# A graph layer on one core: the paired region is read in two parts, z before the residual, and one comparison per round of one-hots

## The chip, the cores and the metric

The kernel runs on 1 core of one Trainium2 chip. The time is the device time of one execution in microseconds (us); lower is better. TensorE does the matrix products, VectorE (DVE) and ScalarE (ACT) the element work, GpSimd (POOL) issues the indirect DMAs, and SyncE (SP) the plain ones.

## What is computed

There are 3125 nodes with 64 features and 53125 edges with 64 attributes each. src is the node that an edge's message is summed into, dst the node that the message reads. The weights are drawn larger than in a trained net; shapes do not change.

```python
h = relu(layernorm(x))                                   # 3125 x 64
msg = concat(h[dst], edge_attr)                          # 53125 x 128
m = relu(msg @ W1a.T + b1a) @ W1b.T + b1b                # 128 hidden, 64 out
agg = segment_sum(m, src, 3125) / max(count, 1)
z = relu(concat(h, agg) @ W2a.T + b2a) @ W2b.T + b2b
out = x + concat(z, h) @ Wr.T + br
```

## The kernel before, in words

**Edges in groups.** The edges come sorted by dst, 54 groups of 1024 lanes, two groups to a pair. For each group TensorE makes the hidden layer (line 1232) from the transposed edge attributes and a one-hot of dst over a window of projected nodes; ScalarE takes it through relu (line 1035).

**Buckets by src.** The sum goes by src, and src is in no order. Node n belongs to bucket n mod 25 and is row n div 25 of it (mark holds that row plus one). Every hidden row is scattered to a slot of its bucket's region in DRAM. VectorE and TensorE work out the slot numbers: `ranks_a` compares each lane's bucket number with all bucket numbers (line 637), TensorE counts, `ranks_b` makes `pos_i`. POOL then issues one indirect DMA for 128 rows (line 565): 8 for a group, 300 in all. A group in `ORDER` marked C is handled otherwise: a "perm" round puts its rows two by two into the paired region `pairs_dram`, with 4 indirect DMAs a group (line 548), 64 in all. There are 19 pairs marked O and 8 marked C. POOL takes all of these in the order of the groups.

**Phases.** The O pairs fall into phases of 5, 5, 5, 2, 1 and 1 pairs (`PAIRS`), each with its own region in `slots_dram`, of 4, 4, 4, 2, 1 and 1 tiles of 128 rows per bucket (`C`). The paired region has 3 tiles of 128 pairs per bucket (`CT`), which are 6 tiles of rows.

**Rounds.** A "sum" round loads the regions of up to three buckets into `rows` (line 455, SP, a ring of `RR` = 4 buffers), makes a one-hot of the mark for each tile (`hots`, line 771), multiplies one-hot by rows on TensorE (line 1252, up to 12 tiles, two passes each), and adds the result to `sums` (line 797). Other rounds: "h" makes the residual part of the output (lines 1282, 800), "z" the part of the second layer that comes from h (lines 1285, 803), 7 of each for 25 buckets by four; "ccount", "crank" and "perm" work for the paired region. All rounds share two PSUM banks in turn and come in one list, `rounds`; `after[g]` names those that follow group g. A planner writes it: two queues, the sums (a phase may begin `AFTER_PHASE` groups after its `END_GROUP`) and the node rounds, are emptied as `room` allows. Every engine walks the list in the same order. Phase 0 is summed after groups 16 to 31, phase 1 after 36 to 42, the paired region (index `CH`, 13 rounds of at most two buckets) after 43 to 49, phase 2 after 50 to 53; phases 3 and 4 are `left_over` behind the last group.

**Tail.** The rounds of the last phase (9 rounds) run in the closing loop with the mean, the second layer and the output; ahead of it stand 20 transposes that only keep TensorE at work (line 1323).

**Waits around the change.** VectorE makes a round's one-hots when its load has landed and round r - 2 is multiplied. `ranks_b` and `relu` wait for the scatters of four groups before, as there are four `pay` buffers. SP waits for all scatters of a phase ahead of its first load, and for the round four back; behind that wait stand the loads of later groups' dst and edges. POOL waits for `pos` and `rl` (O groups) or `posc` (C groups).

Of the kernel before, what the change touches and what calls it, by code (L numbers as in the profile page):

```python
# [21 lines left out]
def gnn_layer(nc, x_chunks, x, src_cols, dst, dst_blocks, dst_cols, edges_T, w_early, w_late, out):  # L22
    f32, i32, bf16 = mybir.dt.float32, mybir.dt.int32, mybir.dt.bfloat16
    ALU, ACT, AX = mybir.AluOpType, mybir.ActivationFunctionType, mybir.AxisListType
# [6 lines left out]
    E_REAL = 53125  # L31
    NB, BN = 25, 125
# [35 lines left out]
    END_GROUP = [2 * O_PAIRS[STARTS[ph + 1] - 1] + 2 for ph in range(NPH)] + [2 * C_PAIRS[-1] + 2]  # L68

    def expected(ph):  # L70
        edges = sum(min(E_REAL, EDGE0[i + 1]) - EDGE0[i] for i in O_PAIRS[STARTS[ph]:STARTS[ph + 1]])
# [22 lines left out]
    HR, PR = 2, 4  # L94
    MIDDLE = 127.5
    SCALE = 256
    TB = C + [2 * CT]

    X_PARTS = [(0, 2), (2, 9), (9, NB)]
    HALVES = [(0, 112), (112, BN)]  # L100
# [13 lines left out]
    for ph in sorted(range(NPH + 1), key=lambda ph: END_GROUP[ph] + AFTER_PHASE[ph]):  # L114
        m = min(512 // SW, TPR // TB[ph])
        for b0 in range(0, NB, m):
            sum_rounds.append(("sum", ph, b0, min(m, NB - b0)))
    tail_rounds = [v for v in sum_rounds if v[1] == NPH - 1]
# [9 lines left out]
    FIRST_BAD = 4 + 2 * NPH  # L128
    rounds = []
    after = [[] for _ in range(NG)]  # L130
    queues = [[v for v in sum_rounds if v[1] != NPH - 1], node_rounds]

    def ready(v, g):
        kind, ph = v[:2]
        return kind != "sum" or g >= END_GROUP[ph] + AFTER_PHASE[ph]

    room = 0
    for g in range(NG):
# [27 lines left out]
    first_round = [min(r for r, v in enumerate(rounds) if v[0] == "sum" and v[1] == ph) for ph in range(NPH + 1)]  # L166
    last_perm = [rounds.index(("perm", c, UNITS - 1, 0)) for c in range(len(C_GROUPS))]

    def last_touch(r):
# [4 lines left out]
    with ExitStack() as ctx:  # L174
# [152 lines left out]
        def slow_acc(b):  # L327
            return bank[0:BN, 4 + b // 7, (b % 7) * 65:(b % 7) * 65 + 65]

        def region(ph, b, m):  # L330
            if ph == CH:
                first = C_BEGIN + b * C_CAP
                return pairs_dram[first:first + m * C_CAP, :].rearrange("(v p t) w -> p v (t w)", p=128, t=CT)
            first = BEGIN[ph] + b * C[ph] * 128
            return slots_dram[first:first + m * C[ph] * 128, :].rearrange("(v p t) w -> p v (t w)", p=128, t=C[ph])
# [42 lines left out]
        def _(sp):  # L378
# [61 lines left out]
            load_dst(5)  # L440
            clear(0, 3)
            load_edges(5)
            def load_round(r):
                kind, ph, b0, m = rounds[r]
                if kind != "sum":
                    return
                if r == first_round[ph] and ph == CH:
                    for u in range(CR):
                        sp.wait_ge(s_sc2[u], chunk_scatters_of(u, len(C_GROUPS)))
                elif r == first_round[ph]:  # L450
                    for u in range(PB):
                        sp.wait_ge(s_sc[u], scatters_of(u, 2 * STARTS[ph + 1]))
                if sum_no[r] >= RR:
                    sp.wait_ge(S["ag"], round_of[sum_no[r] - RR] + 1)
                sp.dma_start(round_tiles(r), region(ph, b0, m)).then_inc(s_rows[sum_no[r] % RR], 16)

            loaded = 0
            for g in range(3, NG):
# [123 lines left out]
        def _(dve):  # L582
# [60 lines left out]
            def ranks_b(j):  # L643
                i = O_PAIRS[j]
                dve.wait_ge(S["rk"], j + 1)
                link(V.tensor_tensor(slot_t[:], RANK, eq_all[:, j % 2], ALU.mult))
                link(V.tensor_copy(row_carry[:], RANK_ALL[0:33, PK, :]))
                link(V.tensor_reduce(pos[:], slot_t[:], axis=AX.X, op=ALU.add))
                for v in (0, 1):
                    n = 2 * j + v  # L650
                    u = n % PB
                    if n >= PB:
                        dve.wait_ge(s_sc[u], scatters_of(u, n))
                    V.tensor_copy(pay[:, u, :, MARK], mark[:, 2 * i + v, :])  # L654
                    V.tensor_copy(pos_i[:, u, :], pos[:, v * K:(v + 1) * K]).then_inc(S["pos"], 1)
                if j == 0:
                    link(V.memset(two_rows[:], 0.0))
                    V.memset(two_rows[0:1, :], 1.0)
                    V.memset(two_rows[32:33, :], 1.0)
                if j == PAIRS_BEFORE_CLEAR - 1:  # L660
                    check_first_ranks()
                if j + 1 in STARTS:
# [68 lines left out]
            def take_chunk_ranks(r):  # L731
                kind, n, _, _ = rounds[r]
                W = bank[:, 4 + r % 2, 0:NB * (PK + 1)].rearrange("p (b t) -> p b t", t=PK + 1)
                dve.wait_ge(S["ag"], r + 1)
                link(V.tensor_copy(c_carry[:], W[0:33, :, PK]))
                V.scalar_tensor_tensor(picked[:], W[:, :, 0:PK], -MIDDLE, eq_c[:], ALU.add, ALU.mult).then_inc(S["tk"], 1)
                dve.wait_ge(S["tk"], taken_by[r])
                link(V.tensor_reduce(wx[:, 0, :], picked[:].rearrange("p b t -> p t b"), axis=AX.X, op=ALU.add))
                link(V.tensor_scalar(wx[:, 1, :], wx[:, 0, :], MAGIC * SCALE, -MAGIC * SCALE, ALU.add, ALU.add))
                link(V.tensor_tensor(slot_x[:, n % 2, :], wx[:, 0, :], wx[:, 1, :], ALU.subtract))  # L740
                link(V.scalar_tensor_tensor(dest_x[:, n % 2, :], slot_x[:, n % 2, :], SCALE / 2.0, wx[:, 1, :], ALU.mult, ALU.add))
                split_row(c_parts, c_carry, 2 * SCALE * SCALE, S["cw"])

            def take_unit(r):
# [704 lines left out]
```

## Time and profile before

| | us |
|---|---|
| median of 3 runs | 532.43 (529.04 to 533.17) |
| profiled execution | 532.17 |
| its span, first to last instruction | 530.5 |
| indirect DMAs in it, first start to last start | 14.05 to 484.99 |

The page gives for each engine how long it was busy, then the chain of work that ended last, then groups of instructions by source line with their count, busy time and mean. L565 is line 565 of the kernel above. "Idle before" is the time in which an engine waited ahead of an instruction, with what ended the wait; "issue" means that nothing in the profile held it. The sums below are made against the span, and the 1.7 us between it and the profiled execution's time are added at the end.

### The profile page before, as it was taken

The page shows a single profiled execution, that of the slowest core. Times are in us where ns is not written, and L with a number is a line of the kernel's source. Part 1 is how long each engine was busy: PE and PEld are TensorE (multiplying, and loading weights), DVE is VectorE, ACT ScalarE, POOL GpSimd, SP SyncE. Part 2 cuts the span into 40 slices and gives each one's busy share as a digit, 9 for nine tenths or more (in the row PEclk, how much of TensorE's full clock was granted, in tenths as well). Part 3 has the DMA queues.
Part 4 walks back from the last instruction along what each step waited for, and adds up shares of the span by engine and source line. Part 5 has one row for each costly group of instructions (what it writes and reads, how often), then busy time and mean ns, then how long its engine had stood idle before and what let it go on. Part 6 is the DMA issues. An engine that isn't in the chain of part 4 may idle for free.

```text
span 530.5 us, 9578 instructions
## 1 busy us (share of the span) xinstructions
PE 434.3 (82%) x3133; PEld 392.4 (74%) x3133; DVE 328.3 (62%) x1306; ACT 280.8 (53%) x524; POOL 363.0 (68%) x406
## 2 busy tenths in 40 slices
PE   6627579899999999898589799737989669887785
PEld 4426569878797888878489788737979669887674
DVE  7888253535656658555524657617968556878894
ACT  3344945775768686786646675453355542000074
POOL 4777777777677777777777777777777777775000
PEclk9877766987999998988888899977999797989999
DMA  7998994654949587888444969996999796667631
GB/s 182 308 347 217 302 276 124 204 152 115 293 131 296 149 262 233 251 256 263 154 131 131 341 202 346 330 343 213 344 357 337 252 317 211 215 207 225 160 86 49
DMA packets 62323, 123.48 MB, mean 233 GB/s; under 512 B 9369, under 2 KB 33374, under 8 KB 62270
## 3 DMA queue, kind: packets, MB, share of 16 engines
q1 hardware_dynamic: 49598, 91.25, 57.3%
q0 software_dynamic: 12672, 31.58, 18.0%
q8 instruction: 27, 0.44, 0.3%
q14 instruction: 26, 0.21, 0.1%
HBM read 71.53 MB, written 51.25 MB: 231 GB/s over the span
## 4 chain that ended last, share of the span: by engine, by line
POOL 45%; PE 21%; issue 18%; DMA 7%; DVE 6%; ACT 1%; SPq 0%; POOLq 0%; DVEq 0%
POOL slots_dram L565 35%; POOL pairs_dram L548 10%; PE bank L1252 7%; DMA slots_dram<-pay,pos_i 5%; PE bank L1232 4%; PE bank L1261 2%; PE bank L1282 2%; DMA rows<-slots_dram 2%; DVE oh L771 2%; PE bank L1204 1%; PE bank L1285 1%; PE bank L1351 1%; PE bank L1182 1%; PE bank L1343 1%; ACT sbar L1112 1%
## 5 line engine op out<-in xcount | busy, mean ns | idle before, releaser
L565 POOL DMA_INDIRECT slots_dram<-pay,pos_i x300 | 293.4, 978 | 98.7 <-issue 89.0
L1252 PE MATMUL bank<-rows,oh 128*125 128x130 f32 x1100 | 145.7, 293 | 44.0 <-DVE oh L771 43.7
L1252 PEld LDWEIGHTS bank<-rows,oh 128*125 128x125 f32 x1100 | 138.5, 203 | 49.5 <-issue 47.9
L1046 ACT ACTIVATE eo<-dstb,minus_lane 64x256 f32<-64x256 int32 x190 | 85.1, 494 | 76.0 <-DMA dstb<-in_dst 62.6
L1232 PE MATMUL bank<-pw,eo 128*128 128x128 f32 x856 | 119.6, 299 | 0.9 <-issue 0.7
L1232 PEld LDWEIGHTS bank<-pw,eo 128*128 128x128 f32 x856 | 113.4, 213 | 8.4 <-issue 8.2
L771 DVE TENSOR_SCALAR oh<-marks,rows 128x125 f32<-128x125 f32 x550 | 114.2, 293 | 7.4 <-DMA rows<-slots_dram 6.1
L548 POOL DMA_INDIRECT pairs_dram<-pay,pos_c x64 | 64.0, 1001 | 23.3 <-issue 18.0
L1261 PE MATMUL bank<-hid,xch 116*128 116x131 f32 (+1 forms) x512 | 67.5, 290 | 12.4 <-DVE xch L721 8.5
L1261 PEld LDWEIGHTS bank<-hid,xch 116*128 116x128 f32 (+1 forms) x512 | 64.4, 203 | 14.9 <-issue 9.8
L1051 ACT ACTIVATE eo<-eo,one 64x512 f32<-64x512 f32 x95 | 68.3, 719 | 3.1
L1035 ACT ACTIVATE pay<-bank 128x1024 f32<-128x1024 f32 (+1 forms) x37 | 37.3, 1007 | 37.0 <-PE bank L1232 36.6
L797 DVE TENSOR_TENSOR sums<-sums,bank 125x390 f32<-125x390 f32 (+2 forms) x58 | 29.0, 500 | 39.0 <-PE bank L1252 38.8
L748 DVE TENSOR_TENSOR pos_c<-pay,spare 128x4 int32<-128x4 f32 x16 | 2.6, 165 | 61.5 <-ACT pay L1058 61.5
L721 DVE TENSOR_SCALAR xch<-slot_no,slot_x 116x256 f32<-116x256 f32 x128 | 39.9, 377 | 0.0
L1058 ACT COPY pay<-bank 128x262 f32<-128x262 f32 x64 | 23.6, 378 | 28.1 <-PE bank L1261 27.1
L1035 ACT ACTIVATE hid<-bank 128x1024 f32<-128x1024 f32 x16 | 16.4, 1025 | 37.8 <-PE bank L1232 37.6
L1019 ACT COPY pw<-bank 64x512 f32<-64x512 f32 x54 | 31.0, 575 | 4.2 <-PE bank L1182 3.5
L1182 PE MATMUL bank<-we_in,hT 65*128 65x128 f32 x216 | 31.1, 291 | 0.5 <-issue 0.5
L1182 PEld LDWEIGHTS bank<-we_in,hT 65*128 65x128 f32 x216 | 28.9, 208 | 1.4 <-issue 0.9
L1112 ACT ACTIVATE sbar<-tot,cnt 125x128 f32<-125x128 f32 x25 | 8.3, 393 | 39.5 <-DVE cnt L913 39.4
L654 DVE COPY pay<-mark 128x8 f32<-128x8 f32 x38 | 7.2, 212 | 29.8 <-DMA slots_dram<-pay,pos_i 29.1
(196 smaller groups left out, 355.2 us busy)
## 6 DMA issues: line engine op xcount, KB each, us to landing
rows<-slots_dram SPq DMA_DIRECT2D x24, 864.0 KB, 6.7
dstb<-in_dst SPq DMA_DIRECT2D x54, 256.0 KB, 8.3
eo<-in_edges_T SPq DMA_DIRECT2D x54, 256.0 KB, 3.9
rows<-pairs_dram SPq DMA_DIRECT2D x12, 864.0 KB, 10.0
slots_dram<-zeros SPq DMA_DIRECT2D x9, 756.0 KB, 9.3
slots_dram<-pay,pos_i POOLq DMA_INDIRECT x300
rows<-slots_dram SPq DMA_DIRECT2D x8, 432.0 KB, 4.0
rows<-slots_dram SPq DMA_DIRECT2D x16, 216.0 KB, 3.0
```

What stands on the lines that cost most here:

```text
L548: pool.indirect_dma_start(out=pairs_dram[:, :], out_offset=bass.IndirectOffsetOnAxis(ap=pos_c[:, u, k:k + 1], axis=0), in_=pay2[:, u, k, : ...
L565: pool.indirect_dma_start(out=slots_dram[:, :], out_offset=bass.IndirectOffsetOnAxis(ap=pos_i[:, u, k:k + 1], axis=0), in_=pay[:, u, k, :] ...
L721: last = V.tensor_scalar(perm[:, n % PR, 256 * t:256 * t + 256], slot_no[0:TILE_A].rearrange("p h s -> p (h s)"), slot_x[0:TILE_A, c // 2 ...
L771: last = V.tensor_scalar(oh2[:, r % 2, t, :], marks[:], rows[:, sum_no[r] % RR, t, MARK:ONE], None, ALU.is_equal)
L1019: A.copy(pw[p, g % WB, :, :], bank[p, 7, :].rearrange("p (k h) -> p k h", h=HID)).then_inc(S["pc"], 1)
L1035: A.activation(target, bank[:, b:b + 2, :].rearrange("p b (k h) -> p (b k) h", h=HID)[:, 0:KT[g], :], ACT.Relu).then_inc(S["rl"], 1)
L1046: last = A.activation(eo[p, g % EB, a * HB:(a + 1) * HB], dstb[p, g % DB // 2, a * HB:(a + 1) * HB], ACT.Square, bias=minus_lane[p, g // 2 ...
L1051: A.activation(e, e, ACT.Relu, scale=-1.0, bias=one[p, :]).then_inc(S["oha"], 1)
L1182: last = T.matmul(bank[:, 7, c * HID:(c + 1) * HID], hT_all[:, n0:n0 + 2 * WS], we_in[0:D + 1, :], start=True, stop=True, skip_group_check ...
L1232: last = T.matmul(bank[:, 2 * (g % 2) + k // 4, (k % 4) * HID:(k % 4 + 1) * HID], eo[:, u, k * 128:(k + 1) * 128], pw[:, g % WB, a, :], st ...
L1252: last = T.matmul(o[0:BN, v * SW:(v + 1) * SW], oh2[:, r % 2, n, :], rows[:, sum_no[r] % RR, n, 0:SW], start=(t == 0), stop=(t == TB[ph] - ...
L1261: last = T.matmul(o[:, side * HW:(side + 1) * HW], perm[0:n, perm_no[r] % PR, 256 * t + 128 * side:256 * t + 128 * side + 128], hid[0:n, c ...
```

## The change

The paired region is read in two reads instead of one. A read is (phase, first tile, tiles, pairs that must be in): `READS` replaces the phases in the planner. Its first tile of 128 pairs per bucket is read when five of the eight C pairs are in, four groups after the fifth (from group 30 on), in 9 rounds of three buckets and 6 tiles of rows; the other two tiles are read when all eight are in, in 9 rounds of three buckets and 12 tiles. The first tile is now 128 successive pairs of a bucket and not every third. One more check on the device, `check_early`, makes sure that each bucket's first tile is full by then. By the planner's rules the first tile's rounds follow groups 32, 35 and 36, phase 1's follow 39 to 43, the other two tiles' 44 to 48; from phase 2 on nothing moves.

The seven z rounds come ahead of the seven h rounds.

`hots` makes all one-hots of a round with one TENSOR_TENSOR in place of one TENSOR_SCALAR per tile.

```diff
+    READS = [(ph, 0, C[ph], PAIRS[ph]) for ph in range(NPH)]
+    READS = READS[:-1] + [(CH, 0, 1, 5), (CH, 1, CT - 1, len(C_PAIRS))] + READS[-1:]
+    NREADS = len(READS)
+    EARLY = [n for n, (ph, t0, nt, pairs) in enumerate(READS) if pairs < (len(C_PAIRS) if ph == CH else PAIRS[ph])]
...
-    TB = C + [2 * CT]
+    TB = [2 * nt if ph == CH else nt for ph, t0, nt, pairs in READS]
+    END_GROUP = [2 * C_PAIRS[pairs - 1] + 2 if ph == CH else 2 * O_PAIRS[STARTS[ph] + pairs - 1] + 2 for ph, t0, nt, pairs in READS]
...
-    AFTER_PHASE = [4, 4, 4, 2, 1, 0, 4]
+    AFTER_READ = [4, 4, 4, 2, 1, 4, 4, 0]
...
     node_rounds = [("check", 0, 0, 0)]
+    node_rounds += [("z", 0, b, min(Z_BUCKETS, NB - b)) for b in range(0, NB, Z_BUCKETS)]
     node_rounds += [("h", 0, b, min(H_BUCKETS, NB - b)) for b in range(0, NB, H_BUCKETS)]
-    node_rounds += [("z", 0, b, min(Z_BUCKETS, NB - b)) for b in range(0, NB, Z_BUCKETS)]
...
+                per = pairs_dram[first:first + m * C_CAP, :].rearrange("(v s) w -> v s w", s=C_CAP)
...
+            return per[:, t0 * 128:(t0 + nt) * 128, :].rearrange("v (p t) w -> p v (t w)", t=nt)
...
-                if r == first_round[ph] and ph == CH:
+                if r == first_round[n] and ph == CH:
                     for u in range(CR):
-                        sp.wait_ge(s_sc2[u], chunk_scatters_of(u, len(C_GROUPS)))
+                        sp.wait_ge(s_sc2[u], chunk_scatters_of(u, 2 * pairs))
...
-                for t in range(m * TB[ph]):
-                    last = V.tensor_scalar(oh2[:, r % 2, t, :], marks[:], rows[:, sum_no[r] % RR, t, MARK:ONE], None, ALU.is_equal)
-                last.then_inc(S["oh2"], 1)
+                n = m * TB[ph]
+                V.tensor_tensor(oh2[:, r % 2, 0:n, :], marks[:].unsqueeze(1).to_broadcast((128, n, BN)),
+                                rows[:, sum_no[r] % RR, 0:n, MARK:ONE].to_broadcast((128, n, BN)), ALU.is_equal).then_inc(S["oh2"], 1)
...
+            def check_early(n, row, first, unit):
+                at = EARLY_BAD + EARLY.index(n)
+                link(V.tensor_tensor(region_fill[:, 0:NB], row, first, ALU.subtract))
+                link(V.tensor_reduce(bad[:, at:at + 1], region_fill[:, 0:NB], axis=AX.X, op=ALU.min))
+                link(V.tensor_scalar(bad[:, at:at + 1], bad[:, at:at + 1], unit * (upto_tile(n) - 0.5), None, ALU.is_lt))
```

## Rows read from the trace of the kernel before

**Rows 1.** The page: busy time of the engines; the chain by engine.

```profile
PE 434.3 (82%) x3133; PEld 392.4 (74%) x3133; DVE 328.3 (62%) x1306; ACT 280.8 (53%) x524; POOL 363.0 (68%) x406
...
POOL 45%; PE 21%; issue 18%; DMA 7%; DVE 6%; ACT 1%; SPq 0%; POOLq 0%; DVEq 0%
```

**Rows 2.** Waits of POOL: line <- releaser: us in all, times, longest us.

```profile
POOL slots_dram L565 <- issue: 89.0, 292, 0.3
...
POOL pairs_dram L548 <- DVE pos_c L748: 5.3, 5, 2.7
```

**Rows 3.** Timeline of POOL: start us, us, engine line op out<-in [idle before].

```profile
14.05 1.13 POOL L565 DMA_INDIRECT slots_dram<-pay,pos_i  x1 [7.58 <-ACT pay L1063]
...
136.80 1.45 POOL L548 DMA_INDIRECT pairs_dram<-pay,pos_c  x1 [2.69 <-DVE pos_c L748]
...
484.99 0.95 POOL L565 DMA_INDIRECT slots_dram<-pay,pos_i  x1 [0.30 <-issue]
```

**Rows 4.** Timeline of SP at 497 us: the last phase's first load.

```profile
497.04 0.36 SPq L455 DMA_DIRECT2D rows<-slots_dram  x1
```

**Rows 5.** Timeline from 425 us: the one-hots of one full round.

```profile
435.11 2.49 DVE L771 TENSOR_SCALAR oh<-marks,rows 128x125 f32<-128x125 f32 x12
```

**Rows 6.** Lines: count, ns min/median/max, first and last start, forms.

```profile
L637 DVE TENSOR_TENSOR eq<-srcq,bucket_row x19: 573/584/593, 7.5 to 443.8; 128x416 bf16<-128x416 f32 x19
...
L610 DVE TENSOR_TENSOR xch<-xch,stat x3: 293/624/1224, 5.8 to 32.4; 125x128 f32<-125x128 f32 x1, 125x448 f32<-125x448 f32 x1, 125x1024 f32<-125x1024 f32 x1
...
L797 DVE TENSOR_TENSOR sums<-sums,bank x58: 277/554/562, 148.5 to 500.5; 125x390 f32<-125x390 f32 x40, 125x260 f32<-125x260 f32 x12, 125x130 f32<-125x130 f32 x6
```

**Rows 7.** Timeline, 24 to 36 us: two-operand instructions and scatters.

```profile
27.96 1.22 DVE L596 TENSOR_TENSOR xch<-xs,stat 125x1024 f32<-125x1024 f32 x1
...
28.26 1.76 POOL L565 DMA_INDIRECT slots_dram<-pay,pos_i  x1 [0.30 <-issue]
...
32.37 1.22 DVE L610 TENSOR_TENSOR xch<-xch,stat 125x1024 f32<-125x1024 f32 x1
...
32.85 1.57 POOL L565 DMA_INDIRECT slots_dram<-pay,pos_i  x1 [0.30 <-issue]
```

**Rows 8.** Timeline near 103 and 443 us: L637 and the scatters.

```profile
103.40 1.45 POOL L548 DMA_INDIRECT pairs_dram<-pay,pos_c  x1 [1.47 <-DVE pos_c L748]
103.43 0.58 DVE L637 TENSOR_TENSOR eq<-srcq,bucket_row 128x416 bf16<-128x416 f32 x1
...
443.69 0.96 POOL L565 DMA_INDIRECT slots_dram<-pay,pos_i  x1 [0.31 <-issue]
443.79 0.58 DVE L637 TENSOR_TENSOR eq<-srcq,bucket_row 128x416 bf16<-128x416 f32 x1
```

**Rows 9.** Timeline of POOL: first and last of 54 scatters under L771.

```profile
144.88 1.03 POOL L565 DMA_INDIRECT slots_dram<-pay,pos_i  x1 [0.30 <-issue]
...
482.39 1.04 POOL L565 DMA_INDIRECT slots_dram<-pay,pos_i  x1 [0.30 <-issue]
```

**Rows 10.** Chain that ended last, in time: start us, us, what.

```profile
76.84 2.13 PE bank L1282 x8
...
116.18 3.97 PE bank L1285 x4
...
428.30 5.59 DMA slots_dram<-pay,pos_i
...
478.79 4.75 DMA rows<-slots_dram
...
499.75 2.18 PE bank L1323 x20
```

**Rows 11.** Lines, columns as in Rows 6: taking h and z.

```profile
L800 DVE TENSOR_TENSOR xr<-xr,bank x7: 221/421/422, 81.0 to 116.2; 125x256 f32<-125x256 f32 x6, 125x64 f32<-125x64 f32 x1
...
L803 DVE TENSOR_SCALAR zh<-bank,z_bias x7: 342/730/739, 118.4 to 234.2; 128x500 f32<-128x500 f32 x6, 128x125 f32<-128x125 f32 x1
```

**Rows 12.** The page, costliest groups: busy us, mean ns | idle before.

```profile
L565 POOL DMA_INDIRECT slots_dram<-pay,pos_i x300 | 293.4, 978 | 98.7 <-issue 89.0
```

More of the change, by code:

```diff
@@ L67, in gnn_layer, with expected @@
     FIRST_GROUP = [2 * O_PAIRS[STARTS[ph]] for ph in range(NPH)] + [NG]
-    END_GROUP = [2 * O_PAIRS[STARTS[ph + 1] - 1] + 2 for ph in range(NPH)] + [2 * C_PAIRS[-1] + 2]
-    def expected(ph):
-        edges = sum(min(E_REAL, EDGE0[i + 1]) - EDGE0[i] for i in O_PAIRS[STARTS[ph]:STARTS[ph + 1]])
+    def expected(ph, pairs=None):
+        upto = STARTS[ph + 1] if pairs is None else STARTS[ph] + pairs
+        edges = sum(min(E_REAL, EDGE0[i + 1]) - EDGE0[i] for i in O_PAIRS[STARTS[ph]:upto])
         return edges / NB
@@ L96, in gnn_layer, with upto_tile @@
     SCALE = 256
-    TB = C + [2 * CT]
+    READS = [(ph, 0, C[ph], PAIRS[ph]) for ph in range(NPH)]
+    READS = READS[:-1] + [(CH, 0, 1, 5), (CH, 1, CT - 1, len(C_PAIRS))] + READS[-1:]
+    NREADS = len(READS)
+    EARLY = [n for n, (ph, t0, nt, pairs) in enumerate(READS) if pairs < (len(C_PAIRS) if ph == CH else PAIRS[ph])]
+    def upto_tile(n):
+        return 128 * (READS[n][1] + READS[n][2])
+    for n in EARLY:
+        ph, _, _, pairs = READS[n]
+        if ph == CH:
+            u = UNITS * 2 * pairs
+            assert upto_tile(n) <= u * (UNIT / NB / 2 + 0.25) - 4.4 * math.sqrt(u * (UNIT / NB / 4 + 0.0625))
+        else:
+            assert upto_tile(n) <= min(LEAST[ph], expected(ph, pairs) - 4.4 * math.sqrt(expected(ph, pairs)))
+    TB = [2 * nt if ph == CH else nt for ph, t0, nt, pairs in READS]
+    END_GROUP = [2 * C_PAIRS[pairs - 1] + 2 if ph == CH else 2 * O_PAIRS[STARTS[ph] + pairs - 1] + 2 for ph, t0, nt, pairs in READS]
     X_PARTS = [(0, 2), (2, 9), (9, NB)]
@@ L110, in gnn_layer @@
     Z_BUCKETS, H_BUCKETS = 4, 4
-    AFTER_PHASE = [4, 4, 4, 2, 1, 0, 4]
+    AFTER_READ = [4, 4, 4, 2, 1, 4, 4, 0]
     sum_rounds = []
-    for ph in sorted(range(NPH + 1), key=lambda ph: END_GROUP[ph] + AFTER_PHASE[ph]):
-        m = min(512 // SW, TPR // TB[ph])
+    for n in sorted(range(NREADS), key=lambda n: END_GROUP[n] + AFTER_READ[n]):
+        m = min(512 // SW, TPR // TB[n])
         for b0 in range(0, NB, m):
-            sum_rounds.append(("sum", ph, b0, min(m, NB - b0)))
-    tail_rounds = [v for v in sum_rounds if v[1] == NPH - 1]
+            sum_rounds.append(("sum", n, b0, min(m, NB - b0)))
+    tail_rounds = [v for v in sum_rounds if v[1] == NREADS - 1]
     node_rounds = [("check", 0, 0, 0)]
+    node_rounds += [("z", 0, b, min(Z_BUCKETS, NB - b)) for b in range(0, NB, Z_BUCKETS)]
     node_rounds += [("h", 0, b, min(H_BUCKETS, NB - b)) for b in range(0, NB, H_BUCKETS)]
-    node_rounds += [("z", 0, b, min(Z_BUCKETS, NB - b)) for b in range(0, NB, Z_BUCKETS)]
     def matmuls(v):
@@ L127, in gnn_layer @@
     ROUNDS_FROM, FULL_FROM, EARLY_SHARE, SHARE, C_SHARE, MOST = 7, 10, 10, 23, -8, 32
-    FIRST_BAD = 4 + 2 * NPH
+    EARLY_BAD = 4 + 2 * NPH
+    FIRST_BAD = EARLY_BAD + len(EARLY)
     rounds = []
     after = [[] for _ in range(NG)]
-    queues = [[v for v in sum_rounds if v[1] != NPH - 1], node_rounds]
+    queues = [[v for v in sum_rounds if v[1] != NREADS - 1], node_rounds]
     def ready(v, g):
         kind, ph = v[:2]
-        return kind != "sum" or g >= END_GROUP[ph] + AFTER_PHASE[ph]
+        return kind != "sum" or g >= END_GROUP[ph] + AFTER_READ[ph]
     room = 0
@@ L165, in gnn_layer @@
     round_of = {n: r for r, n in sum_no.items()}
-    first_round = [min(r for r, v in enumerate(rounds) if v[0] == "sum" and v[1] == ph) for ph in range(NPH + 1)]
+    first_round = [min(r for r, v in enumerate(rounds) if v[0] == "sum" and v[1] == n) for n in range(NREADS)]
     last_perm = [rounds.index(("perm", c, UNITS - 1, 0)) for c in range(len(C_GROUPS))]
@@ L328, in slow_acc, with region @@
             return bank[0:BN, 4 + b // 7, (b % 7) * 65:(b % 7) * 65 + 65]
-        def region(ph, b, m):
+        def region(n, b, m):
+            ph, t0, nt, _ = READS[n]
             if ph == CH:
                 first = C_BEGIN + b * C_CAP
-                return pairs_dram[first:first + m * C_CAP, :].rearrange("(v p t) w -> p v (t w)", p=128, t=CT)
-            first = BEGIN[ph] + b * C[ph] * 128
-            return slots_dram[first:first + m * C[ph] * 128, :].rearrange("(v p t) w -> p v (t w)", p=128, t=C[ph])
+                per = pairs_dram[first:first + m * C_CAP, :].rearrange("(v s) w -> v s w", s=C_CAP)
+            else:
+                first = BEGIN[ph] + b * C[ph] * 128
+                per = slots_dram[first:first + m * C[ph] * 128, :].rearrange("(v s) w -> v s w", s=C[ph] * 128)
+            return per[:, t0 * 128:(t0 + nt) * 128, :].rearrange("v (p t) w -> p v (t w)", t=nt)
         def round_tiles(r):
@@ L443, in load_round @@
             def load_round(r):
-                kind, ph, b0, m = rounds[r]
+                kind, n, b0, m = rounds[r]
                 if kind != "sum":
                     return
-                if r == first_round[ph] and ph == CH:
+                ph, _, _, pairs = READS[n]
+                if r == first_round[n] and ph == CH:
                     for u in range(CR):
-                        sp.wait_ge(s_sc2[u], chunk_scatters_of(u, len(C_GROUPS)))
-                elif r == first_round[ph]:
+                        sp.wait_ge(s_sc2[u], chunk_scatters_of(u, 2 * pairs))
+                elif r == first_round[n]:
                     for u in range(PB):
-                        sp.wait_ge(s_sc[u], scatters_of(u, 2 * STARTS[ph + 1]))
+                        sp.wait_ge(s_sc[u], scatters_of(u, 2 * (STARTS[ph] + pairs)))
                 if sum_no[r] >= RR:
                     sp.wait_ge(S["ag"], round_of[sum_no[r] - RR] + 1)
-                sp.dma_start(round_tiles(r), region(ph, b0, m)).then_inc(s_rows[sum_no[r] % RR], 16)
+                sp.dma_start(round_tiles(r), region(n, b0, m)).then_inc(s_rows[sum_no[r] % RR], 16)
             loaded = 0
@@ L661, in ranks_b @@
                     check_first_ranks()
+                for n in EARLY:
+                    ph, _, _, pairs = READS[n]
+                    if ph != CH and j == STARTS[ph] + pairs - 1:
+                        check_early(n, row_carry[0:1, 0:NB], base[:, ph, 0:NB], 1.0)
                 if j + 1 in STARTS:
@@ L741, in take_chunk_ranks @@
                 link(V.scalar_tensor_tensor(dest_x[:, n % 2, :], slot_x[:, n % 2, :], SCALE / 2.0, wx[:, 1, :], ALU.mult, ALU.add))
+                for m in EARLY:
+                    ph, _, _, pairs = READS[m]
+                    if ph == CH and n == pairs - 1:
+                        check_early(m, c_carry[0:1, :], c_first[0:1, :], float(SCALE))
                 split_row(c_parts, c_carry, 2 * SCALE * SCALE, S["cw"])
```

## Prediction

> **What bounds the kernel now.** Read the page's busy shares and its chain first. TensorE is busiest by busy time, yet the chain that ended last runs mostly through POOL [rows 1]. The waits view says why: before 292 of the 300 scatters into slots_dram POOL waits for nothing but its own next issue, 0.3 us each; once it works, its only wait for another engine that matters is for pos_c, 5.3 us in all and 2.7 at most [rows 2], and the longest of these ends at 136.80 [rows 3]. The timeline of POOL shows the pace: one indirect DMA takes 0.96 us, the gap before it is 0.30, so one starts every 1.26 us, from 14.05 to 484.99, and the last one ends at 485.94 [rows 3]. 364 x 1.26 us is 459 of those 472 us. So until 485.94 the kernel is as long as POOL's list of scatters, and anything that lengthens a scatter lengthens the kernel. Behind it stands a tail: the SP timeline shows the first load of the last phase (source line 455) going out at 497.04 [rows 4], 11.1 us after the last scatter ended, because the rounds of phases 3 and 4 are still being worked off; from that load to the end of the span are 530.46 - 497.04 = 33.4 us.
>
> **The comparison.** A round's one-hots are now up to 12 TENSOR_SCALAR (L771) in a row, 2.49 us for 12 [rows 5]; the change makes them one TENSOR_TENSOR over 12 x 125 = 1500 elements, both inputs in SBUF and both broadcast. The trace has this very form: L637, an is_equal of two broadcast f32 SBUF operands, takes 0.584 us for 416 elements, and L610, a TENSOR_TENSOR of two SBUF operands, 1.224 us for 1024 [rows 6]. That is 0.64 us for 608 elements, 1.05 ns each, so 1500 elements take 1.224 + 476 x 0.00105 = 1.72 us, 750 take 0.94, 500 take 0.67, 375 take 0.54. For VectorE that is a gain, 2.49 - 1.72 = 0.77 us per full round.
>
> What it does to POOL is the step that decides. Compare end times. L596 (two SBUF inputs) ends at 27.96 + 1.22 = 29.18; the scatter that began inside it, at 28.26, takes 1.76 instead of 0.96 and ends at 30.02, 0.84 later. L610 ends at 33.59, the scatter begun inside it ends at 34.42: 0.83 later [rows 7]. L637 ends at 104.01, the scatter beside it at 104.85: 0.84 later; there the scatter had begun 0.03 before the comparison. One that began 0.10 before another L637 was left alone at 0.96 [rows 8]. So a scatter that starts while such an instruction runs (or up to about 0.05 before it) stands still until it ends, and then needs its last 0.83 us. As an undisturbed one takes 0.96, the delay is what is left of the comparison at the scatter's start, less 0.13.
>
> By the Trainium skill (SBUF — State Buffer, section Who interferes with whom), a VectorE instruction with two SBUF inputs shares a read port with a GpSimd instruction that reads SBUF, and whichever starts second is fully blocked. The trace agrees, with the 0.83 to 0.84 us above, and an indirect DMA reads its row numbers (pos_i, pos_c) from SBUF.
>
> Now the sum. A scatter starts every 1.26 us. A comparison of 1.72 us is longer than that, so it always catches one and only one: the delay lies between 1.72 + 0.05 - 0.13 = 1.64 and 1.64 - 1.26 = 0.38, mean 1.01. A shorter one catches a scatter only sometimes; with d = its length + 0.05 - 0.13 the mean is d x d / (2 x 1.26): 0.29 for 750 elements (d 0.86), 0.14 for 500, 0.08 for 375. Counting rounds from the planner's rules (25 buckets, at most 3 per round and 12 tiles): phases 0, 1, 2 and the rest of the paired region have 8 rounds of 12 tiles and one of 4 each; the paired region's first tile and phase 3 have 8 of 6 and one of 2; phase 4 has 8 of 3. All run while POOL scatters. That is 32 x 1.01 = 32.3, 16 x 0.29 = 4.6, 4 x 0.14 = 0.6, 8 x 0.08 = 0.6: 38.1 us in all.
>
> Against it stands what the old form costs POOL: 54 of the scatters that start under an L771 take 1.00 to 1.07 instead of 0.96 (the first and the last in [rows 9]), 0.07 on average, 3.8 us. Gone. So POOL ends 34.3 us later, at 520.2. Bounds: 32 x 0.38 for the long ones alone, 12 us, if every start came late in its comparison; 32 x 1.64, 52 us, if every one came early. Starts and rounds have no common beat that I can see in the rows, so I take the mean; chance alone moves it by about 2 us, a common beat by some 9.
>
> **The tail.** With POOL slower, the rounds of phases 3 and 4 no longer queue up behind it. From the point where phase 2's rounds begin (435.11) about 50 us of scatters remain, and the delays add 11; VectorE's and TensorE's rounds of phases 2 to 4 meanwhile get shorter, not longer. So the last phase's load waits only for the last scatter to land: between 0 and 4.6 us after it ends (5.59 from start to landing in the chain at 428.30, with DMA busier than at the end [rows 10]). I take 2.5 instead of 11.1: 8.6 us won back. The 33.4 us of the tail are taken to stay, but for about 1 us: the 20 transposes that stand before its first round now (L1323, 2.18 us [rows 10]) fall into the wait. The cover of those transposes is that wait; were it gone, the 1 us would stay where it is.
>
> **The early read.** It moves 50 of the paired region's 150 tiles to groups 32 to 36, phase 1's rounds to two or three groups later, and leaves phases 2 to 5 where they were. It turns 13 rounds into 18: five loads more on SP and five additions (L797), some 0.55 us each [rows 6], 2.8 us on VectorE, which is busy 62% [rows 1]; three instructions of a check come once. All of it is hidden behind POOL, which runs four groups behind the other engines; with that cover gone it would cost the 2.8 us. SP's new wait, for ten groups of pair scatters, stands in front of later dst and edge loads; those are issued up to three groups ahead, and the scatters waited for lie some seven groups back, so I put it at 0. Bytes stay the same.
>
> **z before h.** A round of h over four buckets costs TensorE 2.1 us (8 matmuls at 76.84), two rounds of z 4.0 (4 at 116.18) [rows 10]: no difference. z costs VectorE 0.73 where h costs 0.42 [rows 11]. Five rounds swapped before 137 us: +1.6 us at most on the way to POOL's pos_c waits, or -3.8 if a kinder order removes those waits (5.3 less five ordinary gaps of 0.3 [rows 2]). Taken as 0.
>
> **Sum.** 530.5 + 34.3 - 8.6 - 1 = 555.2 of span. The profiled execution took 532.17, 1.7 over its span: 556.9. It lies 0.3 below the median of the runs, 532.43. I say 557.0, a ratio of 1.046.
>
> **Rivals.** *Not held.* The comparison doesn't stop a scatter. POOL ends 3.8 earlier. VectorE saves 0.77 twice in phase 2 and about 0.1 to 0.15 in each of 18 rounds of phases 3 and 4, which wait for loads too (4.75 us in the chain at 478.79 [rows 10]): 4 in all. With 1 in the tail, 532.4 - 8.8 = 523.6, faster. It decides if the indirect DMAs under a comparison stay at 0.96. Against it stand the four scatters of [rows 7, 8], one of them left alone because it began first: 0.06. The Trainium skill (SBUF — State Buffer, Who interferes with whom) also tells of a probe in which a tensor_tensor did not stall DMA; the rows here show the opposite for indirect DMAs, with 0.49 to 0.80 us of delay. *Half as long.* The comparison runs at two elements per cycle, 0.94 for 1500 elements: 32 x 0.29 plus little, +10 - 3.8 on POOL, -9.6 behind it: about 529, within 1%. L637, in the same form, speaks against it: 0.03. *A common beat.* Rounds come in pairs, the second comparison some 0.5 us after the first. A blocked scatter ends 0.83 after the first comparison and the next starts at 1.13, 0.6 into the second: delay 1.72 - 0.6 - 0.13 = 1.0, the mean again. But where TensorE paces rounds the second may start 1.2 or more after the first, and either catch a start at its very beginning (1.6) or one a full cycle later (0.4). At 0.5 on average POOL loses 16 us less: 541. At 1.5 it loses 16 more: 573. 0.05 each beyond the range below.
>
> **How the numbers follow.** My forecast within the range, 0.81; above it 0.05; slower but below it 0.05; half as long 0.03; not held 0.06. The low end is a mean delay of 0.7 with a short landing (556.9 - 10 - 2), 545; the high end is 1.3 with a late landing, 568. Slower by over 1% (the least that a measurement of this kernel can tell from no change): 0.81 + 0.05 + 0.05 = 0.91; within 1% 0.03; faster 0.06.
>
> **What would show it.** Right: the mean of L565 rises from 0.978 us [rows 12] to about 1.08; scatters of 1.3 to 2.6 us, each ending 0.83 after a comparison; one comparison of 12 tiles near 1.72; POOL's last scatter near 520; the last phase's first load 1 to 5 us behind it instead of 11. Wrong: scatters at 0.96 under the comparisons (not held), a comparison below 1 us (half as long), or POOL idle on pos_c or a hidden layer in mid-kernel, which would mean that SP's new wait or the extra rounds reach it.

## The result, and the profile after

| | before | after |
|---|---|---|
| median of 10 runs, us | 531.76 (527.90 to 539.28) | 554.50 (548.46 to 559.24) |
| profiled execution / its span, us | 532.17 / 530.5 | 554.64 / 552.9 |
| last indirect DMA ends | 485.94 | 513.67 |
| the last phase's first load, after that | 11.1 | 5.96 |
| from that load to the end | 33.4 | 33.3 |

The ratio is 1.042 (95% interval 1.038 to 1.047): slower, where 557.0 us in a range of 545 to 568 had been forecast.

The page of the changed kernel, busy time and chain by engine, then the groups that answer to [rows 1, 12] (L589 is what L565 was, L572 what L548 was, L803 what L771 was):

```profile
PE 434.4 (79%) x3133; PEld 393.0 (71%) x3133; DVE 302.0 (55%) x836; ACT 280.1 (51%) x524; POOL 391.6 (71%) x406
...
POOL 42%; PE 23%; issue 15%; DMA 9%; DVE 7%; ACT 2%; SPq 0%; POOLq 0%; DVEq 0%; ACTq 0%
...
L589 POOL DMA_INDIRECT slots_dram<-pay,pos_i x300 | 315.3, 1051 | 98.7 <-issue 88.7
...
L803 DVE TENSOR_TENSOR oh<-marks,rows 128x1500 f32<-128x1500 f32 (+4 forms) x72 | 82.7, 1150 | 14.7 <-DMA rows<-slots_dram 11.2
L572 POOL DMA_INDIRECT pairs_dram<-pay,pos_c x64 | 70.6, 1103 | 22.5 <-issue 18.9
```

VectorE is busy for 26 us less than before, TensorE as long as before, and POOL's busy time has grown by 28.6 us with the same 364 indirect DMAs. POOL's waits have not grown (compare [rows 2]); its waits in the changed kernel:

```profile
POOL slots_dram L589 <- issue: 88.7, 291, 0.3
...
POOL pairs_dram L572 <- DVE pos_c L780: 3.6, 2, 2.7
```

So POOL doesn't wait longer, its instructions take longer. The timeline of the changed kernel (start, us, engine, line) at two neighbouring comparisons shows how, and below them the last scatter and the last phase's first load, which answer to [rows 3, 4]:

```profile
479.30 1.72 DVE L803 TENSOR_TENSOR oh<-marks,rows 128x1500 f32<-128x1500 f32 x1
...
480.04 1.82 POOL L589 DMA_INDIRECT slots_dram<-pay,pos_i  x1 [0.30 <-issue]
...
481.41 1.71 DVE L803 TENSOR_TENSOR oh<-marks,rows 128x1500 f32<-128x1500 f32 x1
...
482.17 1.78 POOL L589 DMA_INDIRECT slots_dram<-pay,pos_i  x1 [0.30 <-issue]
...
512.47 1.20 POOL L589 DMA_INDIRECT slots_dram<-pay,pos_i  x1 [0.30 <-issue]
...
519.63 0.36 SPq L479 DMA_DIRECT2D rows<-slots_dram  x1
```

The first comparison ends at 481.02, the scatter that began inside it at 481.86, 0.84 later; the second pair gives 483.12 and 483.95, 0.83. All 32 comparisons of 12 tiles (1.71 to 1.77 us) caught exactly one scatter each and lengthened it by 0.37 to 1.54 us, 0.89 on average, 28.5 in all; the 40 shorter ones add 3.3. Against these 31.8 us stand 3.7 that the old form had cost (54 scatters that start under an L771 in the kernel before); delays under other instructions are 0.3 us more in this execution. So the 364 durations sum to 357.47 us before and 385.95 after, 28.5 more, and the gaps between them to 0.8 less. POOL ends 27.7 us later. The comparisons are not held in turn: 21 of the 32 began while a scatter was already running, and they took no longer (1.71 to 1.72 us) than the others. The tail gives 5.1 + 0.2 back: 530.46 + 27.7 - 5.3 = 552.9.

### The profile page after: what moved, and what is told of

Same layout as the page of the kernel before. It is cut to its first block, busy times and chain, and to the rows that moved or that the text cites. A ratio compares the mean times of both kernels' runs of the same rounds, so it can differ in the third digit from the quotient of the medians.

```text
span 552.9 us, 9131 instructions
## 1 busy us (share of the span) xinstructions
PE 434.4 (79%) x3133; PEld 393.0 (71%) x3133; DVE 302.0 (55%) x836; ACT 280.1 (51%) x524; POOL 391.6 (71%) x406
## 4 chain that ended last, share of the span: by engine, by line
POOL 42%; PE 23%; issue 15%; DMA 9%; DVE 7%; ACT 2%; SPq 0%; POOLq 0%; DVEq 0%; ACTq 0%
POOL slots_dram L589 31%; POOL pairs_dram L572 11%; PE bank L1290 7%; PE bank L1270 5%; DMA slots_dram<-pay,pos_i 4%; DMA dstb<-in_dst 2%; PE bank L1299 2%; PE bank L1323 2%; DMA rows<-slots_dram 2%; PE bank L1242 2%; DVE oh L803 1%; PE bank L1220 1%; PE bank L1320 1%; PE bank L1389 1%; PE bank L1381 1%
## 5 line engine op out<-in xcount | busy, mean ns | idle before, releaser
L589 POOL DMA_INDIRECT slots_dram<-pay,pos_i x300 | 315.3, 1051 | 98.7 <-issue 88.7
L1290 PE MATMUL bank<-rows,oh 128*125 128x130 f32 x1100 | 150.0, 299 | 61.1 <-DVE oh L803 60.7
L1290 PEld LDWEIGHTS bank<-rows,oh 128*125 128x125 f32 x1100 | 142.8, 209 | 66.8 <-issue 65.8
L1270 PE MATMUL bank<-pw,eo 128*128 128x128 f32 x856 | 116.5, 294 | 1.2 <-issue 0.7
L1270 PEld LDWEIGHTS bank<-pw,eo 128*128 128x128 f32 x856 | 110.6, 209 | 6.7 <-issue 6.7
L803 DVE TENSOR_TENSOR oh<-marks,rows 128x1500 f32<-128x1500 f32 (+4 forms) x72 | 82.7, 1150 | 14.7 <-DMA rows<-slots_dram 11.2
L572 POOL DMA_INDIRECT pairs_dram<-pay,pos_c x64 | 70.6, 1103 | 22.5 <-issue 18.9
L829 DVE TENSOR_TENSOR sums<-sums,bank 125x390 f32<-125x390 f32 (+1 forms) x63 | 33.3, 528 | 60.5 <-PE bank L1290 60.2
L1096 ACT COPY pay<-bank 128x262 f32<-128x262 f32 x64 | 23.6, 378 | 27.9 <-PE bank L1299 27.7
```

The lines of the kernel that those rows point to most:

```text
L572: pool.indirect_dma_start(out=pairs_dram[:, :], out_offset=bass.IndirectOffsetOnAxis(ap=pos_c[:, u, k:k + 1], axis=0), in_=pay2[:, u, k, : ...
L589: pool.indirect_dma_start(out=slots_dram[:, :], out_offset=bass.IndirectOffsetOnAxis(ap=pos_i[:, u, k:k + 1], axis=0), in_=pay[:, u, k, :] ...
L803: V.tensor_tensor(oh2[:, r % 2, 0:n, :], marks[:].unsqueeze(1).to_broadcast((128, n, BN)), rows[:, sum_no[r] % RR, 0:n, MARK:ONE].to_broad ...
L829: V.tensor_tensor(sums[:, b0:b0 + m, :], sums[:, b0:b0 + m, :], summed(r), ALU.add).then_inc(S["tk"], 1)
L1270: last = T.matmul(bank[:, 2 * (g % 2) + k // 4, (k % 4) * HID:(k % 4 + 1) * HID], eo[:, u, k * 128:(k + 1) * 128], pw[:, g % WB, a, :], st ...
L1290: last = T.matmul(o[0:BN, v * SW:(v + 1) * SW], oh2[:, r % 2, n, :], rows[:, sum_no[r] % RR, n, 0:SW], start=(t == 0), stop=(t == TB[ph] - ...
```

## The experiments

Each ratio is to runs of the kernel before on the same chip, whose median is 531 us in all of them.

### Which part costs

**The comparison alone**, in the kernel before:

```diff
-                for t in range(m * TB[ph]):
-                    last = V.tensor_scalar(oh2[:, r % 2, t, :], marks[:], rows[...], None, ALU.is_equal)
+                V.tensor_tensor(oh2[:, r % 2, 0:n, :], marks[...], rows[...], ALU.is_equal)
```

> The kernel before with the one comparison per round alone. Theory: 36 comparisons of 12 tiles, each catching one scatter for 0.9 us, and 8 of 6 tiles at 0.2: POOL ends some 30 us later, near 516, and the time is 551 to 559, ratio 1.035 to 1.05. Rival (the early read or the order costs the time): 528 to 534.

554.5 us, ratio 1.042 (1.034 to 1.050). Its page:

```profile
L565 POOL DMA_INDIRECT slots_dram<-pay,pos_i x300 | 315.7, 1052 | 98.8 <-issue 89.9
...
L548 POOL DMA_INDIRECT pairs_dram<-pay,pos_c x64 | 70.0, 1093 | 23.3 <-issue 18.3
```

One part of the change has the whole of its cost. The last indirect DMA ends at 514.22, their durations sum to 385.7.

**The rest of it**: the changed kernel with one TENSOR_SCALAR per tile, as before (the diff above the other way round).

> The changed kernel with a round's one-hots made as before, one TENSOR_SCALAR per tile; the early read and the order of z and h stay changed. Theory (the comparison holds the scatters): no scatter stands still under a one-hot, POOL's last scatter ends near 486 us as before, the time is 532, ratio 0.99 to 1.01. Rival (the early read, its wait on SP or the order of z and h costs the time): near 554, ratio 1.03 or more.

544.6 us, ratio 1.027 (1.018 to 1.035): a miss. Without the comparison it should have come back to 532; instead the rest costs 13 us by itself, though beside the comparison it seemed to cost nothing. The scatters are as short as before (sum 359.4), but POOL waits elsewhere; its waits in this run:

```profile
POOL pairs_dram L572 <- DVE pos_c L780: 14.7, 7, 4.0
```

**No hold, all else kept**: the changed kernel, with marks read from PSUM. A copy of marks' first 63 columns stands in free columns of the two banks of the rounds; the first instruction compares it with the rows, the second does the other 62 columns by the same copy plus 63.

```diff
-                V.tensor_tensor(oh2[:, r % 2, 0:n, :], marks[...], rows[...], ALU.is_equal)
+                V.tensor_tensor(oh2[:, r % 2, 0:n, 0:63], near[...], seen[...], ALU.is_equal)
+                V.scalar_tensor_tensor(oh2[:, r % 2, 0:n, 63:BN], seen[...], -63.0, near[:, 0:BN - 63][...], ALU.add, ALU.is_equal)
```

> The changed kernel with the row marks read from PSUM instead of SBUF, so that the comparison has one SBUF input; it is made in two instructions of 63 and 62 columns over all tiles of the round, together as many elements as before. Theory (two SBUF inputs hold the scatter): scatters stay at 0.96 us under the comparisons, POOL ends near 482, the time is 520 to 529. Rival (any long VectorE instruction holds POOL, however it reads): one scatter caught per instruction of 0.9 us, POOL ends above 495, the time is above 538.

534.1 us, ratio 1.006 (1.001 to 1.010). The timeline of this run, at one round of 12 tiles:

```profile
467.22 0.94 DVE L807 TENSOR_TENSOR oh<-bank,rows 128x756 f32<-128x756 f32 x1
...
467.39 0.96 POOL L589 DMA_INDIRECT slots_dram<-pay,pos_i  x1 [0.32 <-issue]
...
468.08 0.92 DVE L809 SCALAR_TENSOR_TENSOR oh<-rows,bank 128x744 f32<-128x744 f32 x1
...
468.66 0.96 POOL L589 DMA_INDIRECT slots_dram<-pay,pos_i  x1 [0.30 <-issue]
```

The scatters that start inside the comparisons take 0.96 us: with one operand in PSUM nothing is held. The shorter pieces are not the reason: a two-operand comparison of 750 elements takes the same 0.94 us, and in the changed kernel 7 of its 16 held a scatter, for up to 0.64 us. That it was both operands lying in SBUF, and not VectorE's being busy, is thereby shown, and 20 of the 23 us are back. By the Trainium skill (SBUF — State Buffer, Who interferes with whom), a VectorE instruction with at most one SBUF input, outside the two-port modes, does not contend with GpSimd; the trace agrees, 0.96 us beside 1.82. The time still lies above the expected range, because the early read costs here too (14.4 us of waits on pos_c; without it the time is 525.5, see below).

**The dose**: the changed kernel, comparisons in pieces of three tiles.

```diff
+                for t in range(0, n, 3):
+                    e = min(n, t + 3)
+                    last = V.tensor_tensor(oh2[:, r % 2, t:e, :], marks[...], rows[:, ..., t:e, MARK:ONE][...], ALU.is_equal)
```

> The changed kernel with the comparison cut into pieces of 3 tiles (375 elements, 0.54 us each); the elements compared are the same. Theory (a scatter is held from its start to the end of the one comparison that it starts in, so the delay goes with the square of a piece's length): 0.06 to 0.08 us per piece, 128 + 32 + 16 + 8 pieces, 11 to 15 us in all on POOL in place of the measured 32; POOL ends near 497, the time is 533 to 542. Rival (POOL loses in proportion to the time that two-input comparisons run): the loss stays at 30 us, 552 to 557.

541.9 us, ratio 1.020 (1.012 to 1.027). The pieces, and the scatters' mean, from the page of this run:

```profile
L589 POOL DMA_INDIRECT slots_dram<-pay,pos_i x300 | 301.1, 1004 | 98.7 <-issue 89.3
...
L805 DVE TENSOR_TENSOR oh<-marks,rows 128x375 f32<-128x375 f32 (+1 forms) x188 | 90.6, 535 | 13.5 <-DMA rows<-slots_dram 11.5
```

More busy time in two-operand comparisons (90.6 us, 82.7 in the changed kernel), but 11.6 us of delay instead of 31.8: 180 pieces caught 58 scatters. So it isn't the busy time that costs, but its length in one piece, as the prediction's d x d law has it (it gives 0.08 per piece, measured 0.064). The time of this run holds more than that delay: three waits of POOL on pos_c, 7.7 us together, stand behind 290 us, where the changed kernel has none.

### What the early read costs

**The early read alone**: the kernel before plus the two reads of the paired region (one line of the edit is shown; what belongs to the reads in the change comes with it).

```diff
+    READS = READS[:-1] + [(CH, 0, 1, 5), (CH, 1, CT - 1, len(C_PAIRS))] + READS[-1:]
```

> The early read alone: per-tile one-hots and the residual's rounds ahead of z's, as before; only the paired region's first tile is read after five pairs. Theory E (the early read's rounds make pos_c late, about 10 us of POOL's idle time on pos_c between 290 and 335 us, as with the per-tile one-hots in the changed kernel, 544.6): 540 to 548 us, ScalarE idle more than 10 us once on dstb near 276 us. Rival Z (it was the order of z and the residual): 529 to 534 us and no wait on dstb over 5 us.

543.2 us, ratio 1.025 (1.019 to 1.030). The timeline of this run, SP, ScalarE and POOL:

```profile
246.67 21.53 SPq L479 DMA_DIRECT2D rows<-pairs_dram  x4
...
273.65 0.91 ACT L1084 ACTIVATE eo<-dstb,minus_lane 64x256 f32<-64x256 int32 x2 [14.69 <-DMA dstb<-in_dst]
...
324.81 0.96 POOL L572 DMA_INDIRECT pairs_dram<-pay,pos_c  x1 [3.48 <-DVE pos_c L780]
332.26 1.05 POOL L572 DMA_INDIRECT pairs_dram<-pay,pos_c  x1 [2.70 <-DVE pos_c L780]
```

Read downwards: the planner puts four of the first tile's rounds after group 32, in a ring of four buffers, so SP must see the first of the two rounds that follow group 31 done before the third load goes out. It waits 19.2 us for that, and the four loads take 21.5. Four more after group 36 take 16.25 us from 289.67 on. The dst loads of later groups stand behind these; ScalarE waits 14.7 us for one, the copies that the paired scatters need come late, and POOL waits for pos_c: four waits of 2.6 to 3.5 us after 285 us. Its gaps sum to 125.2 us, before 114.4.

**Only the order on SP**: as above, but the loads of a group's rounds one group later, behind the next dst and edge loads.

```diff
-                for r in after[g - 1]:
+                for r in after[g - 2]:
                     load_round(r)
```

> The early read alone, as in the run beside it, but SP issues the loads of a group's rounds one group later, so that one more group's dst and edge loads are issued ahead of them; TensorE's order of rounds is the same. Theory Q (four loads in one group, in a ring of four buffers, hold SP's queue and with it the dst loads behind them): ScalarE's long idle time on dstb goes or shrinks below 8 us, POOL's idle time on pos_c after 290 us falls from about 11 us to under 5, 530 to 538 us. Rival R (five more rounds of TensorE and VectorE make pos_c late): 540 to 547 us, POOL's idle time on pos_c unchanged.

568.0 us, ratio 1.071 (1.065 to 1.076), far outside both expectations. VectorE's waits in this run:

```profile
DVE oh L803 <- DMA rows<-slots_dram: 49.4, 17, 10.8
...
DVE oh L803 <- DMA rows<-pairs_dram: 17.8, 9, 6.1
```

The wait changed its place. ScalarE's longest idle time on dstb did fall, to 11.6 us, but every round's load now comes late, VectorE waits 67 us for rows (6.8 before), and POOL waits for pos_c from 167 us on. So this run doesn't separate the two theories: it moved all the rounds, not the crowded ones alone.

**Only the crowding**: the early read alone, but at most two of the first tile's rounds after a group.

```diff
+            most = 2 if queue and queue[0][0] == "sum" and queue[0][1] in EARLY else 9
-            while queue and ready(queue[0], g) and room >= matmuls(queue[0]):
+            while queue and ready(queue[0], g) and room >= matmuls(queue[0]) and most > 0:
                 room -= matmuls(queue[0])
+                most -= 1
```

> The early read alone, but no group takes more than two of the first tile's rounds (four in two of the groups as the change has it). Theory Q: the second load of a group then waits for a round that lies a group or two further back, SP is held for less time; ScalarE's idle time on dstb shrinks below 10 us and the time is 530 to 539 us. Rival R (it is the number of rounds, not their crowding): 540 to 547 us.

532.6 us, ratio 1.004 (1.000 to 1.008). The timeline of this run (L481 is the load, L574 the paired scatter):

```profile
239.41 2.70 SPq L481 DMA_DIRECT2D rows<-slots_dram  x2
...
270.61 1.02 ACT L1075 ACTIVATE hid<-bank 128x1024 f32<-128x1024 f32 x1 [9.83 <-PE bank L1272]
...
276.45 1.12 SPq L481 DMA_DIRECT2D rows<-pairs_dram  x2
...
322.28 1.06 POOL L574 DMA_INDIRECT pairs_dram<-pay,pos_c  x1 [2.87 <-DVE pos_c L782]
```

The rounds are as many as with the early read alone; only their crowding is gone. Two loads of one group now take 2.7 us at most up to 320 us, and SP's longest wait for a round is 8.0 us there (ahead of a load at 299.03), not 19.2. From 240 to 330 us ScalarE waits 1.9 us for dst, against 27.5 with the crowding and 4.9 in the kernel before; its long wait is for TensorE, as it was before (9.92 us at 272.15). POOL's gaps sum to 116.6. That the 11 us came from the crowding is shown by the times; that they went by way of SP's ring and the dst loads behind it is read from the two traces.

**The same in the whole change**: the changed kernel with that cap of two.

> The changed kernel whole, but no group takes more than two of the first tile's rounds. Theory M (the two costs don't add: while the comparisons hold POOL back by over 20 us, the crowded loads of SP cost nothing, so taking their crowding away brings nothing): 550 to 557 us, no idle time of POOL on pos_c after 290 us, sum of the scatters' times about 386 us as in the changed kernel. Rival S (the costs add, and the crowding is part of the 23 us): 540 to 546 us.

551.3 us, ratio 1.036 (1.027 to 1.044), which overlaps the changed kernel's 1.042 (1.038 to 1.047). POOL in this run:

```profile
POOL slots_dram L591 <- issue: 89.9, 295, 0.3
...
POOL pairs_dram L574 <- DVE pos_c L782: 6.1, 3, 2.7
```

The two long ones among its waits on pos_c end by 140 us, as before the change [rows 3], and the durations sum to 384.5. Taking the crowding away saved 11 us where it stood alone and 3 by the medians here, no difference that the intervals can tell. The POOL timelines suggest why. When the indirect DMA of a given number starts, and by how much later than before:

```
no.   before   early read alone   comparison alone   changed kernel
201   275.4        +0.4               +8.2              +6.7
221   301.4        +4.9               +8.9              +6.6
241   326.9       +10.6              +11.1              +8.5
361   481.1       +10.8              +28.2             +26.9
```

At 300 us, where pos_c would come late, the comparisons have already put POOL 7 to 9 us behind: it arrives after pos_c does (SP's hold is also shorter there, 15.6 us in place of 21.5). ScalarE still waits for dst, 14.4 us until 268.73, but none of it reaches POOL. The two costs share the same slack, and the larger one is what is seen.

**z ahead of the residual alone**, in the kernel before (the two lines of node_rounds swapped).

> The kernel before with z's rounds ahead of the residual's, nothing else. Theory (both kinds of rounds take one place in each group, so their order moves no time): 529 to 534 us. Rival (the order makes ScalarE or VectorE late on one of POOL's inputs): 536 us or more, or a new idle time of POOL on pos_c or pay over 3 us.

533.4 us, ratio 1.005 (1.001 to 1.009). Nothing new stands in POOL's waits:

```profile
POOL pairs_dram L548 <- DVE pos_c L748: 1.5, 1, 1.5
```

It is slower by 0.1 to 0.9%, and no place for it is known: the profiled execution is the fastest of this run's ten (528.96 us), and POOL ends in it 1.0 us earlier than before; with the early read and TENSOR_SCALARs (544.6 and 543.2 us) it makes no difference that can be told.

### The tail

**Rounds ahead of the pay wait**: the changed kernel, where VectorE takes the even group's rounds of the last two pairs before `ranks_b`, not after.

```diff
+                swapped = i >= NP - 2
+                if swapped:
+                    rounds_after(2 * i)
                 if j is not None:
                     ranks_b(j)
...
-                rounds_after(2 * i)
+                if not swapped:
+                    rounds_after(2 * i)
```

> The changed kernel, but in the last two pairs of groups VectorE takes the rounds of the even group before it waits for the pay buffers, not after. Theory W (the last phase's first load came 6 us after the last scatter, not 2.5, because VectorE stood at its waits for pay buffers, 8.13 and 6.05 us, with rounds queued behind them): VectorE's idle time at the copy into pay shrinks below 2 us in these pairs, the first load comes 2 to 3.5 us after the last scatter's end, and the time is 550 to 552.5, 2 to 4 us less than the changed kernel's 554.5. Rival (TensorE's rounds at the lower clock hold the backlog): the load stays 5 to 6 us behind, 553 to 556 us.

550.3 us, ratio 1.035 (1.027 to 1.043). First the changed kernel itself: VectorE's timeline at the copies into pay, then the chain in time (start, us, what), then a table by stretch (busy us of PE, PEld, DVE, ACT, POOL; granted clock; DMA share; GB/s):

```profile
453.42 0.17 DVE L678 COPY pay<-mark 128x8 f32<-128x8 f32 x1 [8.13 <-DMA slots_dram<-pay,pos_i]
...
478.20 0.25 DVE L678 COPY pay<-mark 128x8 f32<-128x8 f32 x1 [6.05 <-DMA slots_dram<-pay,pos_i]
```

```profile
472.46 5.71 DMA slots_dram<-pay,pos_i
...
481.17 8.39 PE bank L1290 x48
...
490.46 5.33 PE bank L1290 x48
```

```profile
480.00:489.50 9.50, 8.33 (x49) 8.36 (x50) 5.32 (x5) 0.00 (x0) 7.93 (x6) 0.63 0.26 79
490.00:496.00 6.00, 6.00 (x57) 6.00 (x56) 3.16 (x5) 0.60 (x1) 4.71 (x5) 1.00 0.64 189
```

VectorE stands for 8.1 and 6.1 us until old scatters have landed and their buffers are free. Behind it stand rounds whose rows are there. TensorE runs dry meanwhile (6.91 us idle before 481.17), and its next 48 matmuls take 8.39 us at a mean granted clock of 0.63 (1.00 is 2.4 GHz, 0.50 would be the lower level, 1.2), where 48 take 5.33 at 1.00. With the rounds first, the timeline reads:

```profile
478.14 0.17 DVE L678 COPY pay<-mark 128x8 f32<-128x8 f32 x1 [1.35 <-DMA slots_dram<-pay,pos_i]
...
515.13 0.95 POOL L589 DMA_INDIRECT slots_dram<-pay,pos_i  x1 [0.30 <-issue]
...
517.46 0.36 SPq L479 DMA_DIRECT2D rows<-slots_dram  x1
```

The last phase's first load goes out 1.4 us after the last scatter's end instead of 6.0 (one wait of 5.74 us for pay remains, at 459 us). The place is shown; that the whole time falls by 4.2 us is less sure, as the intervals overlap.

### Versions that beat both

**z first and marks in PSUM, without the early read** (kernel before with the two edits above).

> The kernel before with z's rounds ahead of the residual's and with a round's one-hots by two comparisons that read marks from PSUM (no early read). Theory: the scatters neither stand still nor does pos_c come late, so POOL ends at about its time of before or up to 4 us earlier (482 to 487 us), and the tail gains what VectorE no longer queues up, 2 to 6 us: 520 to 529 us. Rival (the tail's backlog is held by the order in which VectorE waits for pay buffers, whatever a comparison costs): 529 to 533 us.

525.5 us, ratio 0.990 (0.986 to 0.994). Page and timeline:

```profile
L565 POOL DMA_INDIRECT slots_dram<-pay,pos_i x300 | 289.8, 966 | 98.4 <-issue 88.7
```

```profile
481.52 0.95 POOL L565 DMA_INDIRECT slots_dram<-pay,pos_i  x1 [0.30 <-issue]
...
489.89 0.36 SPq L455 DMA_DIRECT2D rows<-slots_dram  x1
```

POOL ends 3.5 us earlier than before, since no one-hot holds a scatter any more (the durations sum to 353.1), and the tail's load comes 7.4 us behind it instead of 11.1.

**The same with the rounds ahead of the pay wait.**

> The kernel of the fourth run before this (z's rounds first, marks read from PSUM, no early read; 525.5 us), with the rounds of the last two pairs' even groups ahead of the waits for pay buffers. Theory W: it gains what of the tail's delay VectorE's wait still makes there: 521 to 525 us. Rival (with POOL at its full pace VectorE no longer stands at these waits, so nothing is won): 525 to 528 us.

521.3 us, ratio 0.983 (0.975 to 0.990), the fastest kernel of this study. Timeline:

```profile
477.89 0.96 POOL L565 DMA_INDIRECT slots_dram<-pay,pos_i  x1 [0.30 <-issue]
...
483.12 0.36 SPq L455 DMA_DIRECT2D rows<-slots_dram  x1
```

The load now follows 4.3 us behind the last scatter. In this execution POOL also had almost none of its early waits on pos_c (0.8 us; gaps of 111.2 us in all, 115.7 in the run before); those differ from run to run, so the medians, 4.2 us apart, are the better measure. The two intervals overlap, so the size of this gain is not sure.

## Why the prediction was right, and where its terms were not

**What bounds the kernel: held.** POOL's list sets the length, and what lengthened a scatter lengthened the kernel.

**The comparison: mechanism held, size too large.** 1.72 us for 1500 elements as worked out; a scatter that starts under it ends 0.83 to 0.84 us after it; 32 of 32 caught one. "Mean 1.01" measured 0.89, and the shorter comparisons gave 3.3 us in place of 5.8: 31.8 instead of 38.1. What the old form gave back was 3.7, near the 3.8, and POOL's gaps fell by 0.8. So "POOL ends 34.3 us later" is 27.7. The sum assumed starts spread evenly over a comparison. Part of the error is the pairs of rounds: the prediction had the second comparison start 0.5 us after the first, which gives the mean again, but nine of them started 0.12 to 0.39 us after it. The next scatter starts 1.13 us after the first comparison's end, so 0.74 to 1.01 us into the second, and their delays are 0.73 on average. Two that started 1.15 and 1.44 after another caught a scatter a cycle later, 0.49. The other 21 are at 1.00 in this execution, but at 0.80 in that of the comparison alone, so their mean is in part chance.

**The tail: this step failed in its size.** "The rounds of phases 3 and 4 no longer queue up behind it", 2.5 us for the first load and 8.6 won back: they did queue up, the load came at 5.96, and 5.1 were won back. The step counted work and overlooked the order of VectorE's list: a slower POOL frees pay buffers later, VectorE waits for them in order, and the rounds stand behind that wait. With the rounds put ahead, 1.4 us was measured. The 1 us for hidden transposes came to 0.2.

These two errors have opposite signs, -6.6 and +3.5 (and 0.8 for the transposes). That is why the total missed by only 2.3 us in span; the forecast was better than its terms.

**The early read: 0 was right for the changed kernel and the reasoning for it wrong.** "With that cover gone it would cost the 2.8 us" and "I put it at 0" for SP: with the cover gone it costs 12 to 13. The step weighed the added work and SP's new wait for scatters (one wait of 5.8 us in the changed kernel), and not the wait that was there already, for the ring of four, in front of four loads that the planner now crowds into one group. The list of rounds in the prediction had the crowding in it ("groups 32 to 36"); what stood behind the waiting load was named, but not priced. The sign of trouble that the prediction named, POOL idle on pos_c in mid-kernel, showed only once the comparison no longer hid it.

**z before h: held**, 0 within 0.9%.

**The rivals.** Not held: no such thing, but its price, 523.6, was also wrong for the whole change; the run that takes the hold away stands at 534.1, since the early read comes to light there. Without the early read it is 525.5, near the 523.6. Half as long: the comparison took 1.72. A common beat: the mean delay of 0.89 lies inside the forecast's own bounds of 0.7 to 1.3.

## What to carry to other kernels

Fewer and longer instructions on an engine that isn't the bound can slow the one that is: ask which of their operands lie in SBUF and what GpSimd does meanwhile, and price the length of one piece, not the busy time. When the order of rounds changes, look at every in-order queue that carries them (here SP's ring of four and VectorE's wait for pay) and ask what stands behind the instruction that waits. Costs that lean on the same slack need not add: price each both with its cover and without.

## What the runs showed that was not expected

A cost can vanish because another is there: +12 to +13 us for the early read, +23 for the comparison, +23 for both. In the changed kernel TensorE's idle time was followed by a slow stretch: after 6.9 us of idle time its 48 matmuls took 8.39 us (granted clock 0.63 in that stretch) instead of 5.33. And one group's delay of loads on SP, meant to let dst through, cost 25 us more than the crowding it was to cure.
